# Residual rows kept in the output tensor, expert rows added there, empty slots left out of the add, and no copy at the end

## The chip, the cores and the metric

The kernel runs on one core of one Trainium2 chip. The metric is the device time of one execution in microseconds; lower is better. The time before is 2246.5 us, the median of 3 runs that lie between 2244.66 and 2248.64 us.

## The reference

There are 6250 nodes with 256 features, 100000 edges and 8 experts. The cut below leaves out the graph attention itself, which the change does not touch.

```
x = x + gnn(layernorm(x), W, att, src, dst)              # [6250, 256]
t = layernorm(x)
probs = softmax(t @ Wr + br)                             # 8 experts
top_p, top_idx = top_k(probs, 2)
w = top_p / top_p.sum(-1)
xe = layernorm(t) * ln_g[e] + ln_b[e]
y[e] = gelu(xe @ W1[e] + b1[e]) @ W2[e] + b2[e]           # hidden 1024
out = x + w[0] * y[top_idx[0]] + w[1] * y[top_idx[1]]
```

So each output row is a residual row x (after the graph layer) plus two weighted expert rows.

## The kernel before

The program is a chain of blocks, one after the other, with a barrier of all engines between them: `project_nodes`, `edge_plan`, `aggregate` (the graph attention), `route`, `slot_table` and `experts`. There is no scheduler: every engine has its own instruction list in the order in which the code is written, and semaphores join them.

`route` finishes the residual x in a tile `x2` of 49 tiles of 128 nodes (the last has 106 real rows) in 7 chunks of 7 tiles. GpSimd (POOL) makes a chunk, and SyncE (SP) stores it to a scratch tensor in DRAM, `x2d`, at L1154. SP also stores the normalised rows to `xnd` (L1147), which lie one chunk behind. VectorE (DVE) then ranks the experts and counts places long after the last store; the block ends when DVE does.

`slot_table` gives each chosen (token, expert) pair a slot. Slots are filled in tiles of `EP` = 256, and each expert begins a new tile. `ETL` = 56 tiles are always computed. For every slot `token` names the row to gather and `dest` the row to add to. A slot without a token has a `dest` past the nodes, beginning at row `NT * P` = 6272; that is why `x2d` has 6528 rows.

`experts` walks over the 56 tiles. For each, TensorE (PE) turns the gathered rows (`etps`, L1601), runs the first layer one tile ahead (`hps`, L1612) and the second layer (`yps`, L1623). ScalarE (ACT) does the gelu (L1665) and weighs the result (L1677), DVE splits the hidden values in two fp16 parts (L1712, L1714) and moves `yps` to `y` (L1742). `y` has two buffers, and DVE waits on `y_added` for the adds of two tiles before. POOL issues per tile two indirect gathers of 128 rows into `xs` (L1587) and two indirect accumulating DMAs of 128 rows of 1 KB from `y` into `x2d` (L1577). POOL's order is: gathers of tile n+3, then, after a wait for the weighed y and for the adds of the tile before to have landed, the two adds of tile n. Behind the last tile SP waits for all 112 adds and copies `x2d` to the output in five pieces (L1566), then waits for them at the block's end (L1506):

```
sp.wait_ge(y_added, 16 * T * ETL)
for c in range(OUT):
    at = slice(c * NODES // OUT, (c + 1) * NODES // OUT)
    sp.dma_start(out[at, :], K["x2d"][at, :]).then_inc(out_stored, 16)
sp.wait_ge(out_stored, 16 * OUT)
```

Of the kernel before, what the change touches and what calls it, by code (L numbers as in the profile page):

```python
# [14 lines left out]
P = 128  # L15
D = 256
# [6 lines left out]
NODES = 6250  # L23
NT = -(-NODES // P)
TAIL = NODES - (NT - 1) * P
# [29 lines left out]
EP = 2 * P  # L55
# [44 lines left out]
def recycle(nc, numbers):  # L100

    with nc.Block() as block:
        @block.sync
        def _(sp):
            for first, last in numbers:
                sp.sem_clear(range(first, last + 1))
# [960 lines left out]
                group(GROUPS - 2 + h, h, h == 0)  # L1067


def route(nc, K, Wr, br, xnd):  # L1070


    C = 7
    HALVES = ((0, 4), (4, C))
    with ExitStack() as ctx:
# [3 lines left out]
        def sem(name):  # L1079
            return ctx.enter_context(nc.semaphore(name))  # L1080

        X = K["x2"]
# [36 lines left out]
        x2_out = sem("x2_out")  # L1119
# [23 lines left out]
        @block.sync  # L1143
        def _(sp):
            def store_normed(c):
                sp.wait_ge(xn_made, c * C + C)
                sp.dma_start(xnd[c * C * P:(c + 1) * C * P, 0:D].rearrange("(t p) d -> p t d", p=P), xnorm[:, :, :]).then_inc(xn_out, 16)  # L1147

            sp.dma_start(wr[:, :, :], Wr.rearrange("(k p) e -> p k e", p=P)).then_inc(par_in, 16)
            sp.dma_start(brb[:, :], br.partition_broadcast(P)).then_inc(par_in, 16)  # L1150

            for c in range(NT // C):
                sp.wait_ge(x2_ready, c + 1)
                sp.dma_start(K["x2d"][c * C * P:(c + 1) * C * P, :].rearrange("(t p) d -> p t d", p=P),  # L1154
                             X[:, c * C:(c + 1) * C, :]).then_inc(x2_out, 16)
                if c:
                    store_normed(c - 1)
            store_normed(NT // C - 1)
            sp.wait_ge(x2_out, 16 * (NT // C))
            sp.wait_ge(xn_out, 16 * (NT // C))  # L1160

        @block.gpsimd
# [335 lines left out]
def experts(nc, K, xnd, wsplit, ln_g, ln_b, b1, b2, out):  # L1498
# [3 lines left out]

    R, B = 4, 2
    T = EP // P
    OUT = 5
    with ExitStack() as ctx:  # L1506
        def sb(name, shape, dt=F32):
            return ctx.enter_context(nc.sbuf_tensor(name, shape, dt))

        def sem(name):  # L1510
            return ctx.enter_context(nc.semaphore(name))
# [14 lines left out]
        y = sb("y", [P, B, T, D])  # L1526
# [18 lines left out]
        gated = sem("gate_made")  # L1545
        y_gated = sem("y_gated")
        y_added = sem("y_added")
        out_stored = sem("out_stored")
        block = ctx.enter_context(nc.Block())

        @block.sync
        def _(sp):
            sp.dma_start(rowsb1[:, :], b1.rearrange("e (m p) -> (e m) p", p=P)).then_inc(small_in, 16)
            sp.dma_start(rowsln[0:NE * KD, :], ln_g.rearrange("e (k p) -> (e k) p", p=P)).then_inc(small_in, 16)
            sp.dma_start(rowsln[NE * KD:2 * NE * KD, :], ln_b.rearrange("e (k p) -> (e k) p", p=P)).then_inc(small_in, 16)
            sp.dma_start(b2b[:, :, :], b2.partition_broadcast(P)).then_inc(b2_in, 16)

            for e in range(NE):
                for layer in range(2):
                    sp.wait_ge(K["w_in"][e][layer], 16)  # L1560
                    sp.sem_inc(w_here, 1)

            sp.wait_ge(y_added, 16 * T * ETL)
            for c in range(OUT):
                at = slice(c * NODES // OUT, (c + 1) * NODES // OUT)
                sp.dma_start(out[at, :], K["x2d"][at, :]).then_inc(out_stored, 16)  # L1566
            sp.wait_ge(out_stored, 16 * OUT)

        @block.gpsimd
        def _(pool):  # L1570
            def add(n):

                pool.wait_ge(y_gated, T * (n + 1))
                if n:
                    pool.wait_ge(y_added, 16 * T * n)
                for t in range(T):
                    pool.indirect_dma_start(  # L1577
                        out=K["x2d"][:, :], out_offset=bass.IndirectOffsetOnAxis(ap=K["dest"][:, T * n + t:T * n + t + 1], axis=0),
                        in_=y[:, n % B, t, :], in_offset=None, compute_op=ALU.add).then_inc(y_added, 16)

            for n in range(ETL + 2):
                if n >= R:
                    pool.wait_ge(gate_read, n - R + 1)
                for t in range(T):

                    of = T * (n % ETL) + t
                    pool.indirect_dma_start(  # L1587
                        out=xs[:, n % R, t, :], out_offset=None, in_=xnd[:, :],
                        in_offset=bass.IndirectOffsetOnAxis(ap=K["token"][:, of:of + 1], axis=0)).then_inc(x_in[n % R], 16)
                if n >= R - 1:  # L1590
                    add(n - R + 1)
            for n in range(ETL - R + 3, ETL):
                add(n)
# [159 lines left out]
def build(nc, x, src, dst, gnn_W, gnn_att, Wr, br, ln_g, ln_b, W1, b1, W2, b2, out):  # L1753
    def scratch(name, shape, dt=F32):
        return nc.dram_tensor(name, shape, dt).ap()

    zt = scratch("zt", [NT * P, ZW])
    ed_visit = scratch("ed_visit", [(VE + NT) * P, HEADS])
    ids = scratch("ids", [2, P * EC])
    flags_tab = scratch("flags_tab", [VE, FW], BF16)  # L1760
    marks_tab = scratch("marks_tab", [2, VE])
    ed_tab = scratch("ed_tab", [HEADS, VE, P])
    wtab = scratch("wtab", [VE], I32)
    xnd = scratch("xnd", [NT * P, XW])
    wsplit = scratch("wsplit", [NE, 2, P, 2, 2 * HID], F16)
    with ExitStack() as ctx:
        def sb(name, shape, dt=F32):
            return ctx.enter_context(nc.sbuf_tensor(name, shape, dt))

        K = {"ident": sb("ident", [P, P]), "ones": sb("ones", [P, P]), "iota": sb("iota", [P, P]),  # L1770
             "token": sb("token", [P, EP // P * ETL], I32), "gate": sb("gate", [P, NT, 2]), "dest": sb("dest", [P, EP // P * ETL], I32),
             "of_choice": sb("of_choice", [P, EP // P * (ETL + 2), 2]),
             "slot": sb("slot", [P, 2, NT + 7], I32), "erow": sb("erow", [1, P], I32),
             "x2d": scratch("x2d", [NT * P + EP, D]), "used": []}
        constants(nc, K)
        with ExitStack() as nodes:
            K["x2"] = nodes.enter_context(nc.sbuf_tensor("x2", [P, NT, D], F32))
            with ExitStack() as gnn:
                for name, shape, dt in (("srcV", [P, VE], I32), ("dstV", [P, VE], F32), ("wrow", [1, VE], I32)):
                    K[name] = gnn.enter_context(nc.sbuf_tensor(name, shape, dt))  # L1780
                with ExitStack() as lists:
                    for name, shape, dt in (("att_node", [P, NT, 2 * HEADS], F32), ("srcF", [P, EC], F32), ("dstF", [P, EC], F32),
                                            ("dst_part", [P, 2, EC], BF16), ("number", [P, P, HG], BF16)):
                        K[name] = lists.enter_context(nc.sbuf_tensor(name, shape, dt))
                    project_nodes(nc, K, x, gnn_W, gnn_att, src, dst, zt, ed_visit)
                    recycle(nc, [(min(K["used"]), max(K["used"]))])
                    edge_plan(nc, K, ed_visit, ids, flags_tab, marks_tab, ed_tab, wtab)
                K["acc"] = gnn.enter_context(nc.sbuf_tensor("acc", [P, NT, ZW], F32))
                aggregate(nc, K, zt, flags_tab, marks_tab, ed_tab, W1, W2, wsplit)
                route(nc, K, Wr, br, xnd)  # L1790
        with ExitStack() as ffn:
            K["w1"] = ffn.enter_context(nc.sbuf_tensor("w1", [P, NE, 2, KD, HID], F16))
            K["w2"] = ffn.enter_context(nc.sbuf_tensor("w2", [P, NE, 2, MH, D], F16))
            K["w_in"] = [[ffn.enter_context(nc.semaphore(f"w{layer + 1}_in{e}")) for layer in range(2)] for e in range(NE)]
            slot_table(nc, K, wsplit, xnd)
            experts(nc, K, xnd, wsplit, ln_g, ln_b, b1, b2, out)
# [23 lines left out]
```

## Time and profile before

| what | value |
|---|---|
| median of 3 runs | 2246.5 us (2244.66 to 2248.64) |
| the profiled execution's own time | 2243.99 us |
| its span, first to last instruction | 2242.3 us |
| mean granted TensorE clock | 0.792 |
| PE busy | 1542.3 us (69%) |
| POOL busy | 1208.8 us (54%) |
| mean DMA rate | 107 GB/s |

The profiled execution has a time 1.7 us above its span. The share of an engine over the whole span says little here, as the blocks have different limits; the expert block lies from about 1575 us to the end and is the only one besides `route` that the change touches.

### The profile page before, as it was taken

To read this page: it belongs to the slowest core of one execution; us is meant where nothing else is said; L and a number is where in the kernel's file an instruction comes from. 1 tells how busy PE (TensorE), PEld (TensorE's weight loads), DVE (VectorE), ACT (ScalarE), POOL (GpSimd) and SP (SyncE) were. 2 spreads that over 40 slices of the span, in tenths; PEclk is the share of its full clock that TensorE was granted. 3 is DMA by queue.
4 is the path that set the end of the run, shared out by engine and by line. 5 is a ranking of instruction groups with operands and counts; after the bars stand their busy time and mean duration, and the time that the engine had idled before them with its cause. 6 is when DMAs were issued, how large, how long until landed. Compare 5 with 4: busy or idle time off the path is not lost. (4 is left out here: it accounts for less than half of the span.)

```text
span 2242.3 us, 40416 instructions
## 1 busy us (share of the span) xinstructions
PE 1542.3 (69%) x9088; PEld 1147.7 (51%) x9089; DVE 1399.3 (62%) x3376; ACT 1039.5 (46%) x3557; POOL 1208.8 (54%) x1167
## 2 busy tenths in 40 slices
PE   4794002666666666666566566466799999999994
PEld 3683001344443443444344333124688888888884
DVE  4595053666766677667676666956566666666663
ACT  2300004577677676786646557442233333333331
POOL 1003737777777777777777772400344454445442
PEclk9855555777776777778777778685899999999997
DMA  6201035556555565554444341238323222223235
GB/s 204 98 0 33 2 125 148 147 156 176 154 166 165 151 171 161 160 167 112 111 110 113 109 110 33 99 131 261 94 51 49 47 47 47 47 47 48 48 48 139
DMA packets 142956, 240.14 MB, mean 107 GB/s; under 512 B 33595, under 2 KB 104327, under 8 KB 140262
## 3 DMA queue, kind: packets, MB, share of 16 engines
q0 software_dynamic: 63648, 141.85, 26.9%
q1 hardware_dynamic: 79206, 97.37, 13.1%
q14 instruction: 91, 0.75, 0.1%
q8 instruction: 11, 0.18, 0.0%
HBM read 182.74 MB, written 62.78 MB: 109 GB/s over the span
## 5 line engine op out<-in xcount | busy, mean ns | idle before, releaser
L785 POOL DMA_INDIRECT z<-zt,srcV x832 | 795.1, 956 | 287.4 <-issue 183.8
L1051 PE MATMUL ups<-z,hot 128*128 128x260 f32 x1664 | 619.0, 522 | 210.7 <-ACT z L803 150.9
L803 ACT ACTIVATE z<-z 128x64 f32<-128x64 f32 x2496 | 606.6, 333 | 5.2 <-ACT z L815 4.8
L1051 PEld LDWEIGHTS ups<-z,hot 128*128 128x128 f32 x1664 | 387.2, 255 | 407.2 <-DVE acc L966 228.6
L966 DVE TENSOR_TENSOR acc<-ups,acc 128x260 f32 x832 | 349.2, 420 | 227.9 <-PE ups L1051 207.7
L1577 POOL DMA_INDIRECT x2d<-y,dest x112 | 192.5, 1718 | 298.9 <-ACT y L1677 281.8
L1612 PE MATMUL hps<-exT,w 128*128 128x256 f16 x2736 | 309.9, 274 | 6.8 <-issue 5.6
L1623 PE MATMUL yps<-w,hparts 128*128 x2688 | 302.6, 273 | 0.0
L1612 PEld LDWEIGHTS hps<-exT,w 128*128 x2736 | 267.0, 98 | 43.0 <-issue 11.0
L1623 PEld LDWEIGHTS yps<-w,hparts 128*128 128x128 f16 x2688 | 263.0, 98 | 29.8
L1665 ACT ACTIVATE h<-hps,b1T 128x256 f32<-128x256 f32 x456 | 185.4, 473 | 61.1 <-PE hps L1612 45.2
L1677 ACT ACTIVATE y<-y,slot_gate 128x256 f32<-128x256 f32 x112 | 50.8, 500 | 325.6 <-DVE y L1742 325.6
L1712 DVE CAST hparts<-h 128x1024 f16<-128x1024 f32 x114 | 82.2, 721 | 165.6 <-ACT h L1665 165.6
L1587 POOL DMA_INDIRECT xs<-xnd,token x116 | 115.3, 994 | 84.5 <-POOLq L1365 49.5
L941 DVE TENSOR_TENSOR hot<-row_ps,dstV 128x512 f32<-128x512 f32 x208 | 142.8, 686 | 15.4 <-issue 6.3
L808 ACT ACTIVATE factor<-now_max 1x256 f32<-1x256 f32 x26 | 10.8, 414 | 289.0 <-DVE now_max L931 289.0
L1714 DVE TENSOR_TENSOR hparts<-h,hparts 128x1024 f16<-128x1024 f32 x114 | 139.7, 1225 | 3.9
L1021 PE MATMUL col_ps<-ident,es_cols 128*128 128x128 f32 x26 | 12.0, 462 | 156.6 <-DVE es_cols L870 156.6
L1021 PEld LDWEIGHTS col_ps<-ident,es_cols 128*128 128x128 f32 x26 | 4.6, 179 | 168.7 <-DVE es_cols L870 111.0
L971 DVE TENSOR_TENSOR z<-z,ex_ps 128x256 f32<-128x256 f32 x208 | 84.8, 408 | 0.0
L617 PE MATMUL hist<-hiHot,loHot 128*128 128x49 bf16 x784 | 77.1, 272 | 6.4 <-DVE loHot L431 6.3
L617 PEld LDWEIGHTS hist<-hiHot,loHot 128*128 128x128 bf16 x784 | 71.6, 146 | 11.8 <-DVE loHot L431 11.8
(311 smaller groups left out, 1551.3 us busy)
## 6 DMA issues: line engine op xcount, KB each, us to landing
wraw<-in_L_ffn_W_dram SPq DMA_DIRECT2D x64, 256.0 KB
wsplit<-wparts SPq DMA_DIRECT2D x64, 256.0 KB, 3.1
w<-wsplit SPq DMA_DIRECT2D x16, 1024.0 KB, 23.7
z<-zt,srcV POOLq DMA_INDIRECT x832
x2d<-x SPq DMA_DIRECT2D x7, 896.0 KB, 6.3
xnd<-xnorm SPq DMA_DIRECT2D x7, 896.0 KB, 4.8
out_dram<-x2d SPq DMA_DIRECT2D x5, 1250.0 KB, 13.1
x<-in_x_dram SPq DMA_DIRECT2D x6, 896.0 KB, 10.1
```

Source lines behind the costliest of these rows:

```text
L617: mm = pe.matmul(hist[:, 0:NT], loHot[:, s, :, j], hiHot[:, s, :, j], start=False, stop=False)
L785: pool.indirect_dma_start(out=z[:, g % 2, j, :], out_offset=None, in_=zt[:, :], in_offset=bass.IndirectOffsetOnAxis(ap=K["srcV"][:, n:n + ...
L803: ins = act.activation(part, part, ACT.Copy, scale=z[:, h, j, D + hd:D + hd + 1])
L941: dve.tensor_tensor(hot[:, b, :, :], iota.unsqueeze(1).to_broadcast([P, HB, P]), K["dstV"][:, bass.ds(g * GV + HB * k, HB)].unsqueeze(2).t ...
L966: dve.tensor_tensor(rows, ups[j % NB][:, 0:ZW], rows, ALU.add).then_inc(added, 1)
L1051: pe.matmul(ups[j % NB][:, 0:ZW], hot[:, (j // HB) % 2, j % HB, :], z[:, h, j, :], start=True, stop=True).then_inc(multiplied, 1)
L1577: pool.indirect_dma_start(out=K["x2d"][:, :], out_offset=bass.IndirectOffsetOnAxis(ap=K["dest"][:, T * n + t:T * n + t + 1], axis=0), in_= ...
L1587: pool.indirect_dma_start(out=xs[:, n % R, t, :], out_offset=None, in_=xnd[:, :], in_offset=bass.IndirectOffsetOnAxis(ap=K["token"][:, of: ...
L1612: mm = pe.matmul(out, w1[:, bass.ds(e, 1), wp, k, m * P:(m + 1) * P].rearrange("p a h -> p (a h)"), xT[:, s % B, xp, k, :], start=(q == 0) ...
L1623: mm = pe.matmul(yps[t][:, 0:D], hp[:, hpart, s % B, m, t * P:(t + 1) * P], w2[:, bass.ds(e, 1), wp, m, :].rearrange("p a d -> p (a d)"), ...
L1665: act.activation(h[:, m, :], hps[m // 2][:, (m % 2) * EP:(m % 2 + 1) * EP], ACT.Gelu, bias=b1T[:, bass.ds(e, 1), m], scale=1.0 / SC).then_ ...
L1714: dve.tensor_tensor(hp[:, 1, s % B, ms, :], h[:, ms, :], hp[:, 0, s % B, ms, :], ALU.subtract).then_inc(h_split, 1)
```

## The change

`route` stores the residual rows to the output tensor itself: 48 full tiles in seven stores (the last of 6 tiles and no longer 7), then the 106 rows of the last tile in two stores of 96 and 10 rows. `experts` adds into the output. The adds get a bound, `bounds_check=NODES - 1` with `oob_is_err=False`, so that a slot whose `dest` lies past row 6249 is left out. The copy at the end and the tensor `x2d` are gone.

```
-def route(nc, K, Wr, br, xnd):
+def route(nc, K, Wr, br, xnd, out):
...
             for c in range(NT // C):
                 sp.wait_ge(x2_ready, c + 1)
-                sp.dma_start(K["x2d"][c * C * P:(c + 1) * C * P, :].rearrange("(t p) d -> p t d", p=P),
-                             X[:, c * C:(c + 1) * C, :]).then_inc(x2_out, 16)
+                full = min(C, NT - 1 - c * C)
+                sp.dma_start(out[c * C * P:(c * C + full) * P, :].rearrange("(t p) d -> p t d", p=P),
+                             X[:, c * C:c * C + full, :]).then_inc(x2_out, 16)
                 if c:
                     store_normed(c - 1)
             store_normed(NT // C - 1)
-            sp.wait_ge(x2_out, 16 * (NT // C))
+
+            for p0, p1 in ((0, TAIL // 16 * 16), (TAIL // 16 * 16, TAIL)):
+                sp.dma_start(out[(NT - 1) * P + p0:(NT - 1) * P + p1, :], X[p0:p1, NT - 1, :]).then_inc(x2_out, 16)
+            sp.wait_ge(x2_out, 16 * (NT // C + 2))
             sp.wait_ge(xn_out, 16 * (NT // C))
...
             sp.wait_ge(y_added, 16 * T * ETL)
-            for c in range(OUT):
-                at = slice(c * NODES // OUT, (c + 1) * NODES // OUT)
-                sp.dma_start(out[at, :], K["x2d"][at, :]).then_inc(out_stored, 16)
-            sp.wait_ge(out_stored, 16 * OUT)
...
                     pool.indirect_dma_start(
-                        out=K["x2d"][:, :], out_offset=bass.IndirectOffsetOnAxis(ap=K["dest"][:, T * n + t:T * n + t + 1], axis=0),
-                        in_=y[:, n % B, t, :], in_offset=None, compute_op=ALU.add).then_inc(y_added, 16)
+                        out=out[:, :], out_offset=bass.IndirectOffsetOnAxis(ap=K["dest"][:, T * n + t:T * n + t + 1], axis=0),
+                        in_=y[:, n % B, t, :], in_offset=None, bounds_check=NODES - 1, oob_is_err=False,
+                        compute_op=ALU.add).then_inc(y_added, 16)
```

On PE, DVE and ACT the instruction lists are the same in both kernels. The SP list at the end of `route`, before; `x` is the tile `x2`, and the branch is the block's end.

```order
L1154 DMA x2d<-x 128x7x256 [waits x2_ready]
L1147 DMA xnd<-xnorm 128x7x256 [waits xn_made]
L1154 DMA x2d<-x 128x7x256 [waits x2_ready]
L1147 DMA xnd<-xnorm 128x7x256 [waits xn_made] x2
L1075 UNCONDITIONAL_BRANCH [waits xn_out,x2_out]
```

The same place in the changed kernel:

```order
L1155 DMA out_dram<-x 128x7x256 [waits x2_ready]
L1147 DMA xnd<-xnorm 128x7x256 [waits xn_made]
L1155 DMA out_dram<-x 128x6x256 [waits x2_ready]
L1147 DMA xnd<-xnorm 128x7x256 [waits xn_made] x2
L1162 DMA out_dram<-x 96x256
L1162 DMA out_dram<-x 10x256
L1075 UNCONDITIONAL_BRANCH [waits xn_out,x2_out]
```

Two stores without a wait of their own have come in behind the last store of normalised rows, ahead of the wait for all stores that ends the block on SP.

The SP list of `experts`, as a difference; the last branch is the end of the program's last block.

```order
-L1556 DMA b2b<-in_L_ffn_b_dram 128x2048
-L1566 DMA out_dram<-x2d 32x10000 [waits w1_in0,w2_in0,w1_in1,w2_in1,w1_in2,w2_in2,w1_in3,w2_in3,w1_in4,w2_in4,w1_in5,w2_in5,w1_in6,w2_in6,w1_in7,w2_in7,y_added]
-L1566 DMA out_dram<-x2d 32x10000 x4
-L1506 UNCONDITIONAL_BRANCH [waits out_stored]
...
+L1558 DMA b2b<-in_L_ffn_b_dram 128x2048
+L1509 UNCONDITIONAL_BRANCH [waits w1_in0,w2_in0,w1_in1,w2_in1,w1_in2,w2_in2,w1_in3,w2_in3,w1_in4,w2_in4,w1_in5,w2_in5,w1_in6,w2_in6,w1_in7,w2_in7,y_added]
```

The five copies are gone, and the wait for the last adds now stands directly at the block's end. The POOL list of `experts`, from the first gathers on, before:

```order
L1587 DMA xs<-xnd,token 128x258 x8
L1577 DMA x2d<-y,dest 6528x256 [waits y_gated]
L1577 DMA x2d<-y,dest 6528x256
L1587 DMA xs<-xnd,token 128x258 [waits gate_read]
L1587 DMA xs<-xnd,token 128x258
L1577 DMA x2d<-y,dest 6528x256 [waits y_added,y_gated]
```

And in the changed kernel:

```order
L1586 DMA xs<-xnd,token 128x258 x8
L1575 DMA out_dram<-y,dest 6250x256 [waits y_gated]
L1575 DMA out_dram<-y,dest 6250x256
L1586 DMA xs<-xnd,token 128x258 [waits gate_read]
L1586 DMA xs<-xnd,token 128x258
L1575 DMA out_dram<-y,dest 6250x256 [waits y_added,y_gated]
```

Order, number and waits are the same, and only the add's destination and bound differ.

## Rows read from the trace of the kernel before

**Rows 1.** The page: chain that ended last, share of the span.

```profile
PE 27%; issue 1%; DMA 0%; POOL 0%; DVE 0%; POOLq 0%; ACTq 0%; ACT 0%; DVEq 0%
PE hps L1612 13%; PE yps L1623 13%; PE etps L1601 1%; DMA xs<-xnd,token 0%; DMA x2d<-y,dest 0%; POOL x2d L1577 0%; POOLq L1506 0%; POOL xs L1587 0%; DVE y L1742 0%; DVE exT L1704 0%; DVE xe L1699 0%; ACTq L1669 0%; ACT y L1677 0%; DVE exT L1702 0%; ACT h L1665 0%
```

**Rows 2.** Stretches of the expert block: us, busy time by engine, clock, DMA.

```profile
core 0: us, PE busy (x) PEld busy (x) DVE busy (x) ACT busy (x) POOL busy (x), PEclk, DMA share, GB/s
1660.00:2140.00 480.00, 477.57 (x4360) 427.16 (x4358) 302.18 (x521) 181.89 (x438) 236.14 (x174) 1.00 0.29 47
2216.00:2243.00 27.00, 0.00 (x0) 0.00 (x0) 0.00 (x0) 0.00 (x0) 1.56 (x1) 0.50 0.81 247
```

**Rows 3.** Chain that ended last, in order of time, late tiles: start, us, what.

```profile
2184.59 0.44 PE etps L1601 x4
2185.02 5.24 PE yps L1623 x48
2190.26 5.24 PE hps L1612 x48
2195.51 0.44 PE etps L1601 x4
...
2205.41 3.83 DMA x2d<-y,dest
```

**Rows 4.** Timeline of the last tiles: start, us, engine, line, operation [idle before].

```profile
2192.56 1.62 POOL L1577 DMA_INDIRECT x2d<-y,dest  x1 [4.76 <-ACT y L1677]
2194.49 1.98 POOL L1577 DMA_INDIRECT x2d<-y,dest  x1 [0.30 <-issue]
2196.77 1.02 POOL L1587 DMA_INDIRECT xs<-xnd,token  x1 [0.30 <-issue]
2198.09 0.97 POOL L1587 DMA_INDIRECT xs<-xnd,token  x1 [0.30 <-issue]
2203.48 1.62 POOL L1577 DMA_INDIRECT x2d<-y,dest  x1 [4.42 <-ACT y L1677]
2206.15 0.47 PEld L1601 LDWEIGHTS etps<-ident,xs 128*128 128x128 f32 x4
2214.40 1.57 POOL L1577 DMA_INDIRECT x2d<-y,dest  x1 [7.36 <-ACT y L1677]
2216.28 1.56 POOL L1577 DMA_INDIRECT x2d<-y,dest  x1 [0.30 <-issue]
2220.13 3.15 SPq L1566 DMA_DIRECT2D out_dram<-x2d  x5
```

**Rows 5.** Waits of SP's queue from `route` on: total us, times, longest.

```profile
SPq L1566 <- DMA x2d<-y,dest: 641.5, 1, 641.5
SPq L1075 <- PEq L1075: 23.6, 1, 23.6
SPq L1506 <- DMA out_dram<-x2d: 18.6, 1, 18.6
SPq L1160 <- DMA xnd<-xnorm: 4.4, 1, 4.4
```

**Rows 6.** The tile `x2d`: durations in ns (min/median/max), and its DMAs' landing.

```profile
L1577 POOL DMA_INDIRECT x2d<-y,dest x112: 1556/1627/2332, 1608.7 to 2216.3; - x112
L1154 SPq DMA_DIRECT2D x2d<-x x7: 365/564/567, 1416.9 to 1476.5; - x7
DMA to landing us min/median/max: 3.8/6.6/19.2
```

**Rows 7.** The tile `xs`, the gathers: the same columns.

```profile
L1587 POOL DMA_INDIRECT xs<-xnd,token x116: 946/978/1158, 1576.2 to 2198.1; - x116
DMA to landing us min/median/max: 2.7/2.8/4.9
```

**Rows 8.** Waits of DVE from 1630 to 2216 us.

```profile
DVE y L1742 <- PE yps L1623: 44.7, 53, 1.0
```

**Rows 9.** The page's DMA issues: KB each, median us to landing.

```profile
x2d<-x SPq DMA_DIRECT2D x7, 896.0 KB, 6.3
out_dram<-x2d SPq DMA_DIRECT2D x5, 1250.0 KB, 13.1
```

More of the change, by code:

```diff
@@ L1504, in experts @@
     T = EP // P
-    OUT = 5
     with ExitStack() as ctx:
@@ L1547, in experts @@
         y_added = sem("y_added")
-        out_stored = sem("out_stored")
         block = ctx.enter_context(nc.Block())
@@ L1773, in build @@
              "slot": sb("slot", [P, 2, NT + 7], I32), "erow": sb("erow", [1, P], I32),
-             "x2d": scratch("x2d", [NT * P + EP, D]), "used": []}
+             "used": []}
         constants(nc, K)
@@ L1789, in build @@
                 aggregate(nc, K, zt, flags_tab, marks_tab, ed_tab, W1, W2, wsplit)
-                route(nc, K, Wr, br, xnd)
+                route(nc, K, Wr, br, xnd, out)
         with ExitStack() as ffn:
```

## The prediction, made before the changed kernel ran

> **What bounds the kernel now.** I read the chain that ended last first. On the page it ascribes 27% of the span to PE and nothing of weight to POOL or DMA, and names the two expert layers with 13% each [rows 1]; a shared end of 27% is the expert block alone. The stretches confirm it: between 1660 and 2140 us PE is busy 477.57 of 480 us at a granted clock of 1.00, POOL 236.14, and the DMA engines are used to 0.29 [rows 2]. A tile is a PE period of 0.44 + 5.24 + 5.24 = 10.92 us [rows 3]. So in the steady state nothing that POOL, SP or the DMA engines do is on the path, as long as it stays inside that period.
>
> Behind the last tile it is otherwise, and the timeline shows it [rows 4]. The first of the last two adds is issued at 2214.40, the second at 2216.28; SP sees all adds landed and issues the first copy at 2220.13, the five copies take 3.15 us to issue, up to 2223.28, and SP then waits 18.6 us for them to land [rows 5], up to 2241.88. The span ends at 2242.3, which leaves 0.42 us for the end of the block. In the stretch from 2216 us no engine but POOL has work, once for 1.56 us [rows 2]: the copy has no cover at all.
>
> **The change part by part.**
>
> The copy. It goes with its wait. SP's release at 2220.13 is now followed by the end of the block, 0.42 us, in place of 3.15 + 18.6 + 0.42. Gain: 21.75 us. This is the large term, and it is read, not estimated.
>
> The stores in `route`. The rows stored are 6250 in place of 6272, so the seven stores cost no more than before (0.56 us each to issue, 6.3 us to land [rows 6, 9]). Two small stores come behind them, after the last store of normalised rows. They cost SP 2 x 0.56 = 1.1 us of issue, and landing I bound by the big store's 6.3 us: 7.4 us in the worst case. They take over the place of a wait of 4.4 us for the normalised rows (the line L1160), so SP would be at most 3 us later at the block's end. There it now sits 23.6 us for the other engines [rows 5], as DVE is still ranking. Cost 0; without that cover 3 us. Nothing is queued behind them on SP but the barrier.
>
> The adds in the steady state. Number, order and waits on POOL do not change. What changes is the destination, the bound, and the slots left out. There are 56 x 256 = 14336 slots for 12500 chosen pairs, so 1836 rows of 1 KB (13%) are no longer moved. That traffic was no limit. What is unknown is POOL's price for an add with a bound, since no indirect DMA of the trace is checked. POOL's work in a tile period runs from 2192.56 to 2199.06 (1.62, 1.98, 1.02, 0.97 us and the gaps), and then it sits idle for 4.42 us until the weighed y is there [rows 4]. So each of the two adds may become 2.21 us dearer before POOL is the slower. The gathers behind them have room as well: the last is issued at 2198.09, lands some 2.8 us later [rows 7], and PE reads it at 2206.15, thus 5.2 us of reserve. DVE's write of `y`, which waits for the adds of two tiles before, is always released by PE and never by an add [rows 8]. Also the landing has room: second add 1.93 us after the first, 6.6 us median to landing [rows 6], 8.5 in all, of the 10.92 after which the next pair wants to go. Cost in the steady state: 0, hidden by PE's 10.92 us.
>
> The adds at the end. Here issue and landing are on the path. Which rows do the last adds hold? I worked out the routing from the reference's inputs: the experts get 1519, 1538, 2014, 1318, 1639, 1472, 1354 and 1646 pairs, which fill 6+7+8+6+7+6+6+7 = 53 tiles. Tiles 53 to 55 are empty, so all 256 rows of the last two adds are left out. Now from the issue of the first to SP's release is 2220.13 - 2214.40 = 5.73 us. Bound below: an add that moves nothing is as cheap as a gather in issue (0.98 in place of 1.57) and in landing (2.8 in place of 2220.13 - 2216.28 = 3.85 [rows 4, 7]), which gives 0.6 + 1.05 = 1.65 us gained. Bound above: POOL looks at each index and pays as much again, 1.6 us for each of two adds, 3.2 us lost. No row speaks for a dearer issue, and all the data goes; but the completion must still be written. I take half of the lower bound, a gain of 0.8 us, and keep -1.65 and +3.2.
>
> A page bears on this term. The Trainium skill, DMA: Bandwidth & Descriptors, section on the anatomy of one DMA, gives a GpSimd-issued DMA about 2.0 us that do not depend on its size, most of it the write's receipt, plus its bytes over 436 GB/s. By that an add of 131072 bytes has about 0.3 us that depend on its data (an estimate from the page), so dropping all its rows gives 0.3 us and no more, and the sum would be 22.05 us. The gathers carry as many bytes as the adds, land in 2.8 us and not in 3.85, so the rows leave room for more.
>
> The sum: 21.75 + 0 + 0 + 0.8 = 22.55 us. Against the profiled execution, 2243.99 us with a span of 2242.3, this gives 2221.4 us and a span of 2219.75. The median of the runs stands 2.5 us above the profiled time, so the forecast for the median is 2246.5 - 22.5 = 2224.0 us, 1.0% faster. What the measurement can tell from no change is about 0.2%, 4.5 us, a fifth of the gain.
>
> **The rivals.**
>
> (a) The bound makes an add dearer, but by less than 2.2 us. Then the expert loop keeps PE's pace and only the last pair shows it: with a dearer issue of 1 to 2.2 us each, 2 to 4.4 us lost in place of 0.8 won. Time 2226.8 to 2229.2. For it: an add already costs 1.62 us of POOL's time against 0.98 for a gather of as many rows [rows 6, 7], so POOL's time does depend on what is asked of each row. Against it: a compare is small beside what makes a descriptor, and the rows left out need none.
>
> (b) POOL becomes the bound, and the change is slower. If the checked add costs more than 2.21 us extra, each tile is late by twice the excess, over about 55 periods, less the 5 us of reserve in the gathers. It decides from 110 x (e - 2.21) - 5 + 2e = 21.75, e = 2.41 us, an issue of 4.0 us in place of 1.63. With an issue three times as dear (e = 3.26) it is 110 x 1.05 - 5 + 6.5 = 117 us lost, less 21.75: 95 us slower, 2342 us. For it: the price per row is unseen, and 128 indices times 25 ns would do it. Against it: that would be three times what a whole accumulating row costs now (1.63 us / 128 = 12.7 ns).
>
> (c) No change to be told. The copy's time comes back, because something else held the end. For this the trace would have to show work after 2220.13 on another engine or queue, and there is none [rows 2, 4]; or e lies by chance in the narrow stretch about 2.4 us; or adds into the output land later by more than the 2.4 us of room (8.5 to 10.92 us). The landing's spread (3.8 to 19.2 us [rows 6]) has not reached PE, as PE's busy time shows. Time about 2246.
>
> (d) A larger gain: the last adds cost nearly nothing beyond a wait. With the whole 5.73 us gone it would be 2219.0 us; the lower bound above gives 2223.1, and nothing in the rows speaks for more.
>
> **How the numbers follow.** Forecast, with the last pair between -1.65 and +1 us: 0.82; that is 2223.1 to 2225.8, and with the spread of runs (about 2 us either side of the median) 2221 to 2228. Rival (a) 0.09, (b) 0.05, (c) 0.02, (d) 0.02. Faster: 0.82 + 0.09 + 0.02 = 0.93. The range for 8 in 10 takes the forecast's with its spread and the middle of (a): 2220 to 2228.5 us.
>
> **What the new profile would show.** Right: the page has no copies to the output from `x2d`; SP's last wait is for the adds, and the span ends about 0.4 us after it; PE's period stays 10.92 us; the stores of 96 and 10 rows lie under DVE's ranking and SP's wait at that barrier stays near 20 us. The adds' row shows POOL's price with the bound: below 1.6 us, my small term holds; from 2.6 us on it is (a); at 4 us POOL's idle time before the adds is gone and PE has gaps, which is (b). The last add's landing tells the rest. The prediction would be wrong if the checked add is far dearer than the unchecked one, or if an add with nothing to move completes late.

## The result, and the profile after

The changed kernel takes 2225.21 us (median of 6 runs, 2224.21 to 2226.26) against 2246.42 us before (median of 6, 2244.66 to 2248.64). The ratio is 0.9903, with a 95% interval from 0.9893 to 0.9914: 21.2 us faster.

The page of the changed kernel, its head and chain, answers to [rows 1]:

```profile
span 2224.5 us, 40525 instructions
...
PE 28%; issue 0%; DMA 0%; POOL 0%; DVE 0%; POOLq 0%; ACTq 0%; DVEq 0%; ACT 0%
```

PE has 28% of the chain that ended last, 27% before, and no other engine has a share that counts.

The stretch of 1660 to 2140 us (columns as in [rows 2]) has PE as busy as before, 477.60 us, but POOL at 279.67 us where it had 236.14:

```profile
1660.00:2140.00 480.00, 477.60 (x4360) 427.18 (x4359) 301.56 (x526) 179.23 (x432) 279.67 (x175) 1.00 0.28 46
```

The timeline of the end, to be laid beside [rows 4]:

```profile
2210.14 5.40 PE L1622 MATMUL yps<-w,hparts 128*128 x48
...
2218.35 1.57 POOL L1575 DMA_INDIRECT out_dram<-y,dest  x1 [6.55 <-ACT y L1676]
2220.23 1.56 POOL L1575 DMA_INDIRECT out_dram<-y,dest  x1 [0.30 <-issue]
```

There is no copy. I call the time from the end of the last matmul to the end of the span the tail. It is 8.96 us here (the last matmul ends at 2210.14 + 5.40 = 2215.54); before, the last matmul began at 2206.70 and ended at 2212.10, which left 30.2. SP sees the last add landed at 2222.93, 2.7 us after its start. So the tail gives 21.24 us, all of the difference. The span itself shrank by 17.8 us only, because in this execution the expert block began 3.3 us later (first gather 1579.5, before 1576.2). From the first gather to the last matmul's end it is 636.0 us and was 635.9. Run 4 below shows the same start in kernels with and without the change.

Waits of SP's queue from `route` on, beside [rows 5], and the adds and gathers (ns, min/median/max), beside [rows 6, 7]:

```profile
SPq L1509 <- DMA out_dram<-y,dest: 640.9, 1, 640.9
...
SPq L1075 <- PEq L1075: 23.2, 1, 23.2
...
SPq L1164 <- DMA xnd<-xnorm: 2.8, 1, 2.8
SPq L1509 <- PEq L1509: 1.4, 1, 1.4
SPq L1075 <- DMA out_dram<-x: 0.3, 1, 0.3
```

```profile
L1575 POOL DMA_INDIRECT out_dram<-y,dest x112: 1557/1990/2464, 1612.8 to 2220.2; - x112
L1162 SPq DMA_DIRECT2D out_dram<-x x2: 554/844/1134, 1500.3 to 1500.9; - x2
...
L1586 POOL DMA_INDIRECT xs<-xnd,token x116: 945/1031/1593, 1579.5 to 2203.2; - x116
```

The two small stores cost SP 0.3 us of a new wait and leave its wait at the barrier at 23.2 us (23.6 before). Two things were not foreseen: the 1.4 us on the line L1509, a wait of SP for the others at the very end, and POOL's adds and gathers, which have become longer (medians 1.99 for 1.63 us and 1.03 for 0.98).

The line L1509, the block's end, names who holds the end. A DRAIN is the instruction with which an engine ends its part of the block. The columns are its duration in ns, then its start:

```profile
L1509 POOLq DRAIN  x1: 5654/5654/5654, 2218.7 to 2218.7; - x1
...
L1509 SPq DRAIN  x1: 7/7/7, 2223.1 to 2223.1; - x1
```

POOL's drain begins at 2218.7, while the pair is still being issued, and takes 5.65 us, so what counts is its end at 2224.3. SP arrives at 2223.1 and waits. In the trace before, the same instruction was long over when the copy landed:

```profile
L1506 POOLq DRAIN  x1: 7137/7137/7137, 2214.2 to 2214.2; - x1
...
L1506 SPq DRAIN  x1: 7/7/7, 2242.0 to 2242.0; - x1
```

2214.2 + 7.1 = 2221.3, under the copy. With the copy gone, this drain is the next thing that the end of the program waits for.

### The profile page after: what moved, and what is told of

Same layout as the page of the kernel before. It is cut to its first block and busy times, and to the rows that moved or that the text cites. A ratio compares the mean times of both kernels' runs of the same rounds, so it can differ in the third digit from the quotient of the medians.

```text
span 2224.5 us, 40525 instructions
## 1 busy us (share of the span) xinstructions
PE 1549.6 (70%) x9088; PEld 1146.1 (52%) x9089; DVE 1396.0 (63%) x3376; ACT 1040.1 (47%) x3557; POOL 1266.0 (57%) x1167
## 5 line engine op out<-in xcount | busy, mean ns | idle before, releaser
L1575 POOL DMA_INDIRECT out_dram<-y,dest x112 | 232.9, 2080 | 242.9 <-ACT y L1676 217.9
L1586 POOL DMA_INDIRECT xs<-xnd,token x116 | 131.4, 1133 | 84.5 <-POOLq L1369 49.5
```

Source lines behind the costliest of these rows:

```text
L1575: pool.indirect_dma_start(out=out[:, :], out_offset=bass.IndirectOffsetOnAxis(ap=K["dest"][:, T * n + t:T * n + t + 1], axis=0), in_=y[:, ...
L1586: pool.indirect_dma_start(out=xs[:, n % R, t, :], out_offset=None, in_=xnd[:, :], in_offset=bass.IndirectOffsetOnAxis(ap=K["token"][:, of: ...
```

## The experiments

Each time is set beside the kernel before on the same chip, which gave 2249.5 us (runs 1 to 4), 2249.0 (runs 5, 6 and 8) and 2249.3 (run 7 and the first of run 9), some 3 us more than the 2246.4 us above; so only differences and ratios are compared with those above. Tails are those of the profiled execution.

**1. No copy, nothing else.** The output is not written.

```
             sp.wait_ge(y_added, 16 * T * ETL)
-            for c in range(OUT):
-                at = slice(c * NODES // OUT, (c + 1) * NODES // OUT)
-                sp.dma_start(out[at, :], K["x2d"][at, :]).then_inc(out_stored, 16)
-            sp.wait_ge(out_stored, 16 * OUT)
```

> The kernel before without its copy at the end; nothing writes the output. If the gain is the uncovered copy alone: 21.8 us faster than before, 2224.7 us, and from the issue of the first of the last two adds to the span's end 6.2 us in place of 27.9; the adds keep their 1.63 us. Rival, the slots left out carry a part of the gain of the changed kernel (less traffic, an earlier landing): this kernel then stays 1 us or more behind the changed one, 2226 us or above. Rival, storing and adding in the output costs something that the changed kernel pays and this does not: this kernel is then 1 to 3 us faster than 2225.2.

Measured: 2228.1 us, ratio 0.9904 (0.9887 to 0.992); the changed kernel beside it 2227.9 (run 4). The copy alone carries the gain, and neither the rows left out nor the output as destination is worth anything that the clock can tell. The tail is 9.46 us, 0.5 more than that of the changed kernel. From the first of the last two adds to the end it is 2225.9 - 2218.74 = 7.2 us and not 6.2: the end of the block takes 1.4 us here too, where I had 0.42. SP's rows and POOL's drain show the same as above, 2218.5 + 7.17 = 2225.7:

```profile
L1506 POOLq DRAIN  x1: 7174/7174/7174, 2218.5 to 2218.5; - x1
L1506 SPq COMPARE_BRANCH  x1: 33/33/33, 2224.5 to 2224.5; - x1
```

**2. The bound alone.** Adds into `x2d`, copy kept.

```
-                        in_=y[:, n % B, t, :], in_offset=None, compute_op=ALU.add).then_inc(y_added, 16)
+                        in_=y[:, n % B, t, :], in_offset=None, bounds_check=NODES - 1, oob_is_err=False,
+                        compute_op=ALU.add).then_inc(y_added, 16)
```

> The kernel before, with the bound of row 6249 on the adds into x2d and nothing else changed; the rows of empty slots are left out, the copy stays. In the changed kernel an add takes 1.99 us of POOL (median) in place of 1.63, a gather 1.03 in place of 0.98. If the bound does this: 1.99 and 1.03 here too, hidden, so the time is that of before within 0.5 us, or up to 1 us less, since the last adds have no rows and SP sees them 1.1 us earlier (landing 2.7 in place of 3.85 us). If the output as destination did it: 1.63 and 0.98 us here.

Measured: 2249.55 us beside 2249.49, ratio 0.9998 (0.9989 to 1.0008). The adds take 2.01 us (median), the gathers 1.03. So the longer issue does not come from the output as destination. The last add goes at 2223.36 and SP sees it at 2226.08, after 2.72 us.

**3. A bound that leaves nothing out.**

```
-                        in_=y[:, n % B, t, :], in_offset=None, compute_op=ALU.add).then_inc(y_added, 16)
+                        in_=y[:, n % B, t, :], in_offset=None, bounds_check=NT * P + EP - 1, oob_is_err=False,
+                        compute_op=ALU.add).then_inc(y_added, 16)
```

> As the kernel before, with a bound of row 6527 on the adds into x2d: every index is checked and none is left out. If the price of 0.36 us per add is that of checking: the median add is 1.99 us here as well. If it comes from the rows left out: 1.63 us. The last add lands after 3.85 us in both. Time as before, 2246.4 us within 1 us, since 0.4 us per add is far inside POOL's 2.2 us of room; the tail is 0.7 us longer at most.

Measured: 2250.62 us, ratio 1.0 (0.9991 to 1.001); adds 2.01 us, gathers 1.03. So the longer issue does not come from the rows left out. The one effect of the rows left out is on the landing: here the last add goes at 2221.85 and SP sees it at 2225.64, after 3.79 us. Leaving out all 128 rows is worth 1.07 us of landing, and nothing in the issue (1.56 us in both).

**4. The changed kernel again.**

> The changed kernel again, beside the three. 2225.2 us within 1 us. What is looked for is the stretch from the first gather of the experts to the last matmul (632.9 us then, 632.8 before the change, where I take the last matmul's end) and the start of the experts, which lay 3.4 us later in the profile after (1579.5 for 1576.2 us). If that shift is chance it differs again here; if storing to the output makes the block of the routing longer, it stays at 2 to 3 us.

Measured: 2227.92 us (2225.15 to 2228.72), 2.7 us above the expected 2225.2; the kernel before is 3 us higher on this chip too. The expectation's 632.9 and 632.8 us are misreckoned; the rows give 636.0 and 635.9, and this run 636.5. The first gather comes at 1577.9. From the first load of `route` to it, the before had 167.8 us, the changed kernel 169.9 and here 169.2, and the kernels that store to `x2d` 170.4, 169.8 and 169.5 (runs 1 to 3). So the late start does not come from the change: the first profile of the kernel before started early.

**5. SP later by 1 us at the end.**

```
             sp.wait_ge(y_added, 16 * T * ETL)
+            for _ in range(20):
+                sp.sem_inc(idle, 1)
```

> The changed kernel, with 20 increments of an unused semaphore on SP behind its wait for the last adds, about 1 us of SP's time. In the profiles of the changed kernel and of the one without the copy, 1.4 to 1.6 us pass from the landing of the last add to the span's end, where the copying kernel needs 0.4 us from the landing of the copy. Theory: another engine, POOL, which issued the adds, reaches the end of the block only about 1.2 us after its last add has landed, and SP waits for it. Then SP has that time to spare, and from the issue of the last add to the span's end it is 4.3 us as before, within 0.3. Rival: it is SP's own way from its release through the end of the block; then it is 5.2 us or more.

Measured, one run: 4.33 us from the last add (2223.27) to the end of the span (2227.6), 4.27 in the changed kernel. SP's own part is free; its last wait for the others has shrunk from 1.4 us:

```profile
SPq L1509 <- PEq L1509: 0.4, 1, 0.4
```

The rival falls, and with POOL's drain in the rows above it is POOL that ends the program, in this one run and in the profile of the changed kernel.

**6. A dearer add, stood for by fills.** POOL fills a tile that nobody reads ahead of each add, 128x1792 (pool_1) or 128x3584 (pool_2).

```
                 for t in range(T):
+                    pool.memset(busy[:, :], 0.0).then_inc(busied, 1)
+                    pool.wait_ge(busied, T * n + t + 1)
                     pool.indirect_dma_start(
```

> The changed kernel, with a fill of 128x1792 in front of each add on POOL, some 1.6 us, to stand for an add that is dearer by e = 1.6 us. POOL idles about 3.6 us per tile in the changed kernel, so 3.3 us per tile are covered: PE keeps its 10.92 us, and only the last pair shows the price. 3 to 4 us more than the changed kernel, 2231 beside its 2228 on this chip. Rival: POOL's work is on the way of the gathers or of y although it looks idle; then nearly all of 56 x 3.3 = 185 us appears.

> As before with a fill of 128x3584, e = 3.2 us per add: 6.4 us per tile against 3.6 of idle time. POOL becomes the bound with a period near 13.7 us: 2.8 us for each of about 55 tiles, less 5 us of reserve, plus 6.4 at the end, 155 us more, about 2383 us. If the predicted turning point were wrong by much, for example if twice this were covered, only 6 us would appear.

Measured: 2272.1 us (ratio 1.0104, 1.0086 to 1.0123), 44 us over the changed kernel and not 3; and 2436.9 us (1.0834), 209 over it and not 155. The expectation was wrong about its own load. By the groups of POOL between 1600 and 2500 us in pool_1, a fill takes 1.89 us and its semaphore 0.83 more, 5.4 us per tile (4.8, if the 0.30 us are taken off that each add had before it anyway) and not 3.3:

```profile
L1577 POOL MEMSET busy<- 128x1792 f32 x112 | 212.1, 1894 | 28.1 <-ACT y L1680 27.9
```

The wait for the weighed y is gone (27.9 us in all, 3 times, nearly all of it at the start), and PE waits for gathers (22.8 us in 34 waits): POOL is the bound, as rival (b) of the prediction describes it. The expert stretch is 678.4 us in pool_1 and 835.4 in pool_2; 157 us for 2 x 1.49 = 2.99 us more fill per tile is 52.5 tiles, near the 55 of my formula. But in pool_2 the delay reaches PE by another way than the rival's: it waits 21.6 us for gathers and six times as long for DVE's work ahead of the first layer, which the longer fills hold up:

```profile
PE hps L1615 <- DVE exT L1707: 129.8, 53, 3.2
```

The timeline of pool_1 also shows POOL and DVE holding each other up:

```profile
2106.36 1.61 POOL L1577 MEMSET busy<- 128x1792 f32 x1
...
2110.29 1.00 DVE L1702 TENSOR_SCALAR xe<-etps,lnT 128x256 f32<-128x256 f32 x2
2110.70 2.18 POOL L1577 MEMSET busy<- 128x1792 f32 x1
2111.32 1.85 DVE L1705 CAST exT<-xe 128x512 f16<-128x512 f32 x1
```

A fill of 1.61 us takes 2.18 in the second place of every pair, where it begins near DVE's scaling (L1702) and before its cast (L1705). The cast needs 0.43 us alone; the 55 casts that start under a fill take 2.37 in the median.

**7. A later add, by increments in place of fills.** Twenty or 45 increments of an unused semaphore ahead of each add.

```
                 for t in range(T):
+                    for _ in range(20):
+                        pool.sem_inc(idle, 1)
                     pool.indirect_dma_start(
```

> The changed kernel, with 20 increments of an unused semaphore on POOL ahead of each add, about 1 us each, which use no port of the memory: 2 us per tile of the 3.35 us that POOL idles. In the run with fills each add was dearer by the fill and 0.8 us of semaphore, 2.2 us in all, and PE lost time. Theory: as long as the sum stays under 3.35 us per tile PE keeps its period; about 2 us more than the changed kernel, all at the end, where the last adds show it. Rival: POOL is on PE's way earlier than its idle time says; then 20 us or more.

> As the one before with 45 increments, about 2.25 us ahead of each add: 4.5 us per tile, 1.15 us over POOL's idle time. Theory: 55 x 1.15 - 5 + 4.5 = 63 us more than the changed kernel, and POOL shows no wait for the weighed y in the steady state. Rival, the room ends elsewhere, at the landing (the pair waits for the adds of the tile before): then POOL shows waits for the adds and the loss is larger.

Measured: with 20, 2232.4 us (2231.5 to 2232.8), ratio 0.9927. PE is busy 477.35 of 480 us, so the loop keeps its pace; the tail is 11.14 us, 2.2 over the changed kernel's. That is the theory's picture. The time is 4.5 us over the changed kernel's 2227.9 on the other chip; the 2.3 us that are left are not explained. The expert stretch is 639.5 us here, and 635.9 to 639.1 in the kernels without a load. With 45, 2316.6 us (1.0299), 89 us over the changed kernel for 63 expected. PE waits 64 us for gathers:

```profile
PE etps L1603 <- DMA xs<-xnd,token: 64.0, 47, 4.6
```

The 20 increments take 1.9 us, those ahead of the second add mostly under the first one's issue; the 45 take 4.3 us and outlast it, so that the load was about 6 us per tile and not 4.5. No wait of POOL for the adds appears. Two us per tile are thus covered and 4.8 are not; the room of 4.4 us that I read for the unbounded adds lies between, and was not located more closely.

**8. Finer waits at the end of a tile.**

```
-                pool.wait_ge(y_gated, T * (n + 1))
                 if n:
                     pool.wait_ge(y_added, 16 * T * n)
                 for t in range(T):
+                    pool.wait_ge(y_gated, T * n + t + 1)
...
-                act.wait_ge(y_out, T * n + 2 + T)
                 act.wait_ge(gated, n + 1)
                 for t in range(T):
+                    act.wait_ge(y_out, T * n + 2 + t + 1)
```

> The changed kernel, with finer waits in the tail of a tile: ScalarE weighs the first half of y as soon as DVE has made it, and POOL issues the first add as soon as the first half is weighed. In the steady state nothing (PE bound). At the end the first add goes about 0.8 us earlier (DVE's and ScalarE's second halves, 0.38 and 0.45 us), the second 1.9 us behind it as now, so the stretch from the last matmul to the span's end is 8.1 us in place of 9.0. By the clock this is 0.04% and not to be told from no change. Rival: ScalarE's weighing takes its gelu's place for longer, since it now waits for DVE in between; then PE shows gaps and the time goes up by some us.

Measured: 2227.88 us, ratio 0.9899 (0.9882 to 0.9917), not to be told from the changed kernel. The tail is 8.34 us in place of 8.96, 0.6 of the 0.9 expected; PE has no new gaps. The surprise is in the groups of POOL (1600 to 2213 us): bounded adds, yet nearly as short as the unbounded ones (1744 ns in the mean here, 1718 in the kernel before).

```profile
L1575 POOL DMA_INDIRECT out_dram<-y,dest x109 | 190.1, 1744 | 290.4 <-ACT y L1676 268.6 <-issue 21.7
```

**9. No bound, but later.** The kernel before, with ten, then with four increments of an unused semaphore ahead of each pair of adds.

```
+                for _ in range(4):
+                    pool.sem_inc(idle, 1)
                 for t in range(T):
                     pool.indirect_dma_start(
                         out=K["x2d"][:, :],
```

> The kernel before, no bound, with ten increments of an unused semaphore on POOL ahead of each pair of adds, about 0.5 us. The adds with a bound take 2.08 us of POOL in the mean and the gathers 1.13, those without 1.72 and 0.99; but in the kernel with the earlier waits the bounded adds take 1.74 and the gathers 1.01. Theory: the bound itself costs nothing in the issue; it puts a register move of some 0.5 us ahead of the pair, and thus the pair under VectorE's casts of 128x1024, beside which POOL is slower. Then this kernel without a bound shows about 2.1 and 1.13 us. Rival: the check costs 0.36 us and the earlier waits hid it by chance; then 1.72 and 0.99 here. Time as before in either case, within 1 us.

> As the run with ten increments, with four. There the pair began 1.24 us later than before, and its adds took 1.72 us in the mean without a bound, the gathers 1.15. The bound's register move shifts the pair by 0.5 us; four increments should do the same. Theory: the longer issue belongs to the place, so the adds take about 2.1 and the gathers about 1.13 us here, without a bound. Rival: at this place an unbounded add takes 1.72 us, and then 0.36 us is a price of the bound that only shows there.

With ten, 2251.3 us (ratio 1.0008, 0.9998 to 1.0018), 2 us over the kernel before where I expected at most 1, and not to be told from no change: the adds took 1.72 us in the mean, as if the theory were wrong, but the gathers 1.15; and the pair had moved by 1.24 us, not by 0.5 (2.42 us passed from the start of ScalarE's last weighings to the first add, 1.18 before). With four, one run (2248.9 us, beside one of the kernel before with 2252.5), POOL's groups are:

```profile
L1580 POOL DMA_INDIRECT x2d<-y,dest x110 | 222.6, 2024 | 222.4 <-issue 222.4
L1590 POOL DMA_INDIRECT xs<-xnd,token x108 | 145.1, 1344 | 32.9 <-issue 32.9
```

2.02 and 1.34 us, without a bound. The timeline of that run shows the place:

```profile
2109.68 0.69 DVE L1715 CAST hparts<-h 128x1024 f16<-128x1024 f32 x1 [3.08 <-ACT h L1668]
2110.41 1.23 DVE L1717 TENSOR_TENSOR hparts<-h,hparts 128x1024 f16<-128x1024 f32 x1
...
2110.76 2.46 POOL L1580 DMA_INDIRECT x2d<-y,dest  x1 [0.30 <-issue]
...
2112.71 0.43 DVE L1705 CAST exT<-xe 128x512 f16<-128x512 f32 x1
...
2113.53 1.23 POOL L1590 DMA_INDIRECT xs<-xnd,token  x1 [0.30 <-issue]
```

Four increments did not hit the bound's place exactly (1.94 us after the weighing, 1.68 with the bound). Set side by side, with the place read as the time from the last matmul's end to the first of the last two adds, and the mean over all 112 adds and the 108 gathers after the start, all in us:

| kernel | bound | place | add | gather |
|---|---|---|---|---|
| run 8, finer waits | yes | 2.14 | 1.74 | 1.01 |
| before | no | 2.30 | 1.72 | 1.00 |
| changed | yes | 2.81 | 2.08 | 1.15 |
| run 9, four increments | no | 3.06 | 2.02 | 1.34 |
| run 9, ten increments | no | 3.53 | 1.72 | 1.15 |

So the longer issue belongs to the place in the tile and is no price of the bound. What the bound does is put a register move ahead of each add. In the chain of the changed kernel 0.49 us pass ahead of this move:

```profile
L1575 POOLq MOVE  x112: 29/29/29, 1611.9 to 2218.1; - x112
```

```profile
2217.64 0.49 issue
2218.13 0.03 POOLq L1575
```

Without a bound there is no such move. The pair then begins 1.18 us after the weighing (before, run 1), and with it 1.66 to 1.68 us (runs 2 and 3, changed kernel), 0.5 us later.

## Why the prediction held

**The bound of the kernel.** Right: PE keeps its period, 477.60 us busy against 477.57, and the stretch of the expert block is 636.0 us against 635.9.

**The copy, 21.75 us.** Right in mechanism, shown by run 1, and 1.1 us too large. The 0.42 us left for the block's end was read where the copy's own 22 us hid POOL's drain; with the copy gone, the span ends 1.4 to 1.6 us after SP's release, because POOL's drain does (runs 1 and 5). The term measures 22.17 - 1.57 = 20.6 us. I had written that POOL was idle there and never asked what its queue still had to do.

**The last pair, 0.8 us.** 0.64 us, from two terms that I did not have apart: the landing of an add without rows is 1.15 us shorter (2.7 for 3.85 us; runs 2 and 3 give 1.07), and the pair goes 0.5 us later (2.81 us after the last matmul, before 2.30) for the register move. The issue did not get cheaper at all, 1.56 us with or without rows, against my bound below. The Trainium skill, DMA: Bandwidth & Descriptors, section on the anatomy of one DMA, leaves 0.3 us for the bytes of such an add (an estimate from its figures). The 1.07 us of runs 2 and 3 are more than that. The same section gives most of the fixed time to the receipt of the data's write, and I had kept that time for an add that writes nothing; whether the receipt or the bytes make up the difference no run here separates.

The three make 20.6 + 1.15 - 0.5 = 21.24 us, and the medians differ by 21.21; forecast were 22.55. That the tail and the medians agree to 0.03 us is luck: the interval of the ratio leaves 19.3 to 24.0 us. The predicted 2224.0 us is 1.2 us from the 2225.2 measured, and nearly all of that is the end of the block.

**The stores in `route`, 0.** Right: 0.3 us of wait under 23.2 us of cover. They took 1.7 us to issue (0.55 and 1.13) and not 1.1, which the cover hides as well.

**The adds in the steady state, 0.** Right in effect. I named 1.6 us or less per add as the sign for it, and 2.6 as that of rival (a); the row shows 2.0, so by that sign it would have been half of (a). The sign was poor: the time of an issue depends on its place in the tile. The bounded adds take 1.74 us in the mean in run 8 and the unbounded 2.02 in run 9. The room named for it held at 2 us per tile (run 7).

**The landing's room.** The step was misread. The landings of [rows 6] (3.8, 6.6 and 19.2 us) are those of SP's seven stores and five copies, and none is an add's: the trace gives no landing for the adds there. The stores alone have a median of 6.3 us, and the copy of 19.2 us comes when the expert loop is over, so it says nothing about the loop. An add of the last pair but one lands in 3.83 us before the change [rows 3]; the changed kernel's 112 adds land in 2.7 to 6.1 us, median 4.2. The room was larger than I said.

**Rival (b), the slower case.** It did not come, but its mechanism is real: pool_1, pool_2 and the run with 45 increments show POOL as the bound, at the price of about one excess per tile. Only pool_1 and the 45 increments reach PE through the gathers alone; in pool_2 most of PE's waits are for DVE.

## What to carry to other kernels

A transfer that stands behind everything else is worth its full length, and can be read from the timeline: from the release of its first issue to the end of the span. Take off what hid under it: here the drain of the engine that issued the indirect DMAs, found on the block's last line. And before a longer instruction is booked as the price of an option, move the plain instruction to the same place: here the option cost half a microsecond of start, and the longer issue came with the new place also without the option.

## What the runs showed of the hardware

POOL's drain at the end of a block lasts beyond the landing of its last indirect DMA as SP sees it. It ends 1.2 us after that landing where the last adds move rows (before: 2221.3 and 2220.13; run 1: 2225.7 and 2224.5) and 1.4 us after it where all their rows are left out (changed kernel: 2224.3 and 2222.9).

POOL's issue of an indirect DMA gets longer at some places beside DVE's work, but not beside every cast of DVE. Between 1660 and 2140 us of the kernel before, 22 adds have no DVE instruction beside them and 21 have only a cast of 128x1024 that starts under them; all 43 take 1.62 us. The changed kernel's adds become long where they lie beside the subtraction that follows the cast and the scaling after it, and nine of them meet no cast at all and take 2.29 us in the mean. The last pair but one shows it; the cast begins 0.08 us before the add's end:

```profile
2209.12 1.23 DVE L1713 TENSOR_TENSOR hparts<-h,hparts 128x1024 f16<-128x1024 f32 x1
2209.47 2.33 POOL L1575 DMA_INDIRECT out_dram<-y,dest  x1 [0.30 <-issue]
...
2210.69 1.00 DVE L1698 TENSOR_SCALAR xe<-etps,lnT 128x256 f32<-128x256 f32 x2
2211.72 0.43 DVE L1701 CAST exT<-xe 128x512 f16<-128x512 f32 x1
```

The runs moved the place of the adds only and none of DVE's instructions, so that DVE's work is the reason is argued and not shown. Which of its instructions would do it stays open: with ten increments 28 adds meet the subtraction or the scaling and no cast, and take 1.70 us.

A cast that starts under a fill of POOL waits: 0.43 us became 2.37 in the median (pool_1). The Trainium skill, SBUF — State Buffer, section "Who interferes with whom", says that a DVE cast in its two-port mode and a GpSimd instruction share a port pair, and that the later one blocks. The casts under fills agree with it, and so do the adds that stay at 1.62 us when a cast starts under them. That a fill in the second place takes 2.18 us, though it starts before the cast, does not follow from that rule.

An indirect add whose 128 rows are all out of bounds still takes POOL 1.56 us and lands 2.7 us after its start; with its rows it takes 1.56 us too and lands after 3.8.
